# Order of VectorE's and GpSimd's work around the W and K streams, and of the last part, in a layer of RWKV attention and FP4 feed-forward

## The diff under test

On VectorE `head_stats` is cut in two: `head_sums` (the `bn_stats` of the rows) stays where it was, and the combination follows after `head_norm`, behind the W, K and V streams. On GpSimd `y_scale` goes behind the additions to W and K, and `head_rstd` behind the addition to V. In `finish`, ScalarE's copy of row 2's transposed hidden values (`hidden(step, 2)`) goes ahead of `hidden_abs` of row 3 and `affine`, and VectorE's `ffn_round` of row 3 goes ahead of `gated`. The output of a chunk is stored in two parts: rows 0 to 2 once the attention is added, row 3 once its feed-forward is.

```diff
             def store(step):
                 sp.wait_ge(s_att, through(step))
+                sp.dma_start(out_v[step, :, 0:B - 1], ot[:, 0:B - 1]).then_inc(s_store, 16)
                 sp.wait_ge(s_fo, through(step, 4))
-                sp.dma_start(out_v[step], ot).then_inc(s_store, 16)
+                sp.dma_start(out_v[step, :, B - 1:B], ot[:, B - 1:B]).then_inc(s_store, 16)
...
-            sp.wait_ge(s_store, 16 * CHUNKS)
+            sp.wait_ge(s_store, 32 * CHUNKS)
...
                 silu(step, 7)
+                hidden(step, 2)
                 hidden_abs(step, 3)
                 affine(step)
-                hidden(step, 2)
                 hidden(step, 3)
...
-            def head_stats(step):
+            def head_sums(step):
                 v.wait_ge(s_xl[step % XBUFS], through(step // XBUFS, 16))
                 if later(step):
                     v.wait_ge(s_xn, before(step))
                 for b in range(B):
                     v.bn_stats(lnst[:, b, :], xl[:, step % XBUFS, b, :]).then_inc(dve_own, dve_did.one())
+
+            def head_stats(step):
                 v.wait_ge(dve_own, dve_did.total())
                 combine(lnst, lns, C, LN_EPS, sign=-1).then_inc(s_lnvar, 1)
...
-                    v.wait_ge(s_store, before(step, 16))
+                    v.wait_ge(s_store, before(step, 32))
...
                 add_state(prev)
                 if step + 1 < CHUNKS:
-                    head_stats(step + 1)
+                    head_sums(step + 1)
                 ffn_product(prev, 5)
                 stream(step, W_MIX, 0, pair[0])
                 stream(step, K_MIX, 1, pair[1])
...
                 ffn_round(prev, 2)
                 head_norm(step)
+                if step + 1 < CHUNKS:
+                    head_stats(step + 1)
                 decay_tree(step)
...
                 ffn_scale(step, 3)
+                ffn_round(step, 3)
                 gated(step)
-                ffn_round(step, 3)
                 add_down(step, 2)
...
                 if not tail:
+                    head_sums(step + 1)
                     head_stats(step + 1)
...
             v.wait_ge(s_pinit, 1)
+            head_sums(0)
             head_stats(0)
...
                 y_centre(prev)
+                add_x_decay(step)
+                add_x(step, K_MIX, 1)
                 y_scale(prev)
+                scale_hidden(prev, 2)
+                add_x(step, V_MIX, 2)
                 if step + 1 < CHUNKS:
                     head_rstd(step + 1)
-                add_x_decay(step)
-                add_x(step, K_MIX, 1)
-                scale_hidden(prev, 2)
-                add_x(step, V_MIX, 2)
                 add_x(step, R_MIX, 3)
```

## What the kernel has to compute

```python
xn  = layernorm(x)
# attention: 5 mixes (W, K, V, R, G) of each token with the one before it
dxa = shifted(xn) - xn
miu = lambda_ + tanh((xn + dxa * miu_x) @ A_lora) @ B_lora       # 5 of them
w_in, k_in, v_in, r_in, g_in = xn + dxa * miu
k, v, r, g = k_in @ Wk.T, v_in @ Wv.T, r_in @ Wr.T, silu(g_in @ Wg.T)
w = td_miu + tanh(w_in @ td_A) @ td_B
y = wkv6(r, k, v, exp(-exp(w)), u)            # a recurrence over the tokens
att = (groupnorm(y) * gamma + beta) * g @ Wo.T
# feed-forward: inputs and weights rounded to FP4 in blocks of 16
h   = silu(q(xn) @ q(w_gate).T) * (q(xn) @ q(w_up).T)
out = x + att + q(h) @ q(w_down).T
```

## Where the time went without the edit

| what | value |
|---|---|
| median of 3 runs | 720.76 us (719.9 to 721.91) |
| the profiled execution: its own time / its span | 721.44 us / 719.6 us |
| busy: TensorE (PE) / VectorE (DVE) / ScalarE (ACT) / GpSimd (POOL) | 89% / 80% / 44% / 36% |
| the chain that ended last: PE / DVE / POOL / issue | 69% / 16% / 5% / 4% |
| mean granted TensorE clock, share of full | 0.947 |

### Profiler output for the unedited kernel

How to read it: one execution, slowest core, us unless ns; L and a number is a source line. 1 busy time by engine, 2 the same in 40 slices (tenths; PEclk the granted TensorE clock), 3 DMA queues, 4 the chain that set the end, 5 groups by cost and what they waited for, 6 DMA issues and landing times.

```text
span 719.6 us, 16569 instructions
## 1 busy us (share of the span) xinstructions
PE 642.0 (89%) x7034; PEld 465.0 (65%) x7034; DVE 575.5 (80%) x919; ACT 314.7 (44%) x578; POOL 261.2 (36%) x160
## 2 busy tenths in 40 slices
PE   1358699899989999899989999899999999999977
PEld 0124587467946688377855688477865688576965
DVE  1479889887897789977898788987798878887782
ACT  1205365353826336262736426272645437352621
POOL 2154225531362414731262413731254312741150
PEclk9959899899998999899998999899998999999997
DMA  7300000000000100000000000001000000000000
GB/s 208 119 0 1 1 3 2 0 29 32 4 0 1 31 32 1 1 28 4 32 0 1 30 32 2 0 1 32 32 0 1 1 32 3 1 0 3 32 0 29
DMA packets 13545, 13.74 MB, mean 19 GB/s; under 512 B 1504, under 2 KB 13216, under 8 KB 13472
## 3 DMA queue, kind: packets, MB, share of 16 engines
q1 hardware_dynamic: 13472, 12.70, 5.5%
HBM read 8.50 MB, written 4.19 MB: 18 GB/s over the span
## 4 chain that ended last, share of the span: by engine, by line
PE 69%; DVE 16%; POOL 5%; issue 4%; SPq 2%; ACT 2%; DMA 1%; DVEq 0%; ACTq 0%; POOLq 0%
PE gu L348 14%; PE pair L339 12%; PE ft L381 10%; PE pair L417 7%; PE pair L328 4%; PE pair L447 4%; PE pair L559 4%; PE ft L374 3%; DVE gnst L1149 2%; PE pair L459 2%; PE pair L468 2%; DVE rk_all L1096 2%; DVE lns L979 2%; DVE lns L976 1%; POOL xx L1336 1%
## 5 line engine op out<-in xcount | busy, mean ns | idle before, releaser
L1347 POOL TENSOR_TENSOR raw<-hv,hsc 128x704 f32<-128x704 f32 x32 | 44.4, 1387 | 166.1 <-DVE hv L953 166.1
L381 PE MATMUL ft<-wdn,raw 128*128 128x256 f32 (+1 forms) x384 | 98.4, 399 | 4.5 <-ACT raw L767 3.9
L1341 POOL TENSOR_TENSOR xx<-xx,xnt 128x1024 f32<-128x1024 f32 x32 | 75.9, 2373 | 71.9 <-DVE xx L1030 71.9
L339 PE MATMUL pair<-xx,wproj 128*128 128x512 f32 x192 | 98.9, 670 | 0.6 <-POOL xx L1341 0.6
L348 PE MATMUL gu<-wgu_hi,xqt_hi 128*128 128x352 f32 x256 | 90.4, 353 | 1.7 <-DVE hv L1045 1.7
L381 PEld LDWEIGHTS ft<-wdn,raw 128*128 128x128 f32 (+1 forms) x384 | 70.1, 193 | 29.0 <-issue 10.9
L348 PE MATMUL gu<-wgu_hi,xqt_lo 128*128 128x352 f32 x256 | 83.3, 325 | 0.0
L348 PE MATMUL gu<-wgu_lo,xqt_hi 128*128 128x352 f32 x256 | 83.2, 325 | 0.0
L339 PEld LDWEIGHTS pair<-xx,wproj 128*128 128x128 f32 x192 | 40.7, 218 | 58.3 <-issue 58.3
L1096 DVE TENSOR_TENSOR rk_all<-rk_all,dt 128x1024 f32<-128x1024 f32 x48 | 58.9, 1227 | 23.5 <-PE pair L417 23.2
L740 ACT ACTIVATE sg<-gu 128x352 f32<-128x352 f32 x64 | 29.7, 464 | 89.8 <-PE gu L348 88.2
(11 more groups left out here) (152 smaller groups left out, 1272.5 us busy)
## 6 DMA issues: line engine op xcount, KB each, us to landing
xl<-in_x SPq DMA_DIRECT2D x8, 512.0 KB, 3.8
out<-raw SPq DMA_DIRECT2D x8, 512.0 KB, 2.8
raw<-in_w_gu SPq DMA_DIRECT2D x1, 1408.0 KB, 9.5
wproj<-in_w_proj SPq DMA_DIRECT2D x1, 1280.0 KB, 6.3
raw<-in_w_dn SPq DMA_DIRECT2D x1, 704.0 KB, 10.1
wblora<-in_b_lora SPq DMA_DIRECT2D x10, 32.0 KB, 1.9
walora<-in_w_lora SPq DMA_DIRECT2D x1, 160.0 KB, 3.1
wtdb<-in_td_b SPq DMA_DIRECT2D x2, 64.0 KB, 2.5
```

The source lines that it names most:

```text
L339: mm = pe.matmul(to[:, h * N:(h + 1) * N], wproj[:, w, k, h * P:(h + 1) * P], xx[:, f, k, :], start=(k == 0), stop=(k == HALVES - 1))
L381: mm = pe.matmul(dn, hxt[0:w, t, :], wdn[0:w, t, :], start=(t == 0), stop=(t == KT - 1))
L1341: pool.tensor_tensor(x3, x3, xnt0, ALU.add).then_inc(s_xx, 1)
L1347: pool.tensor_tensor(blocked(hx[:, b % 2, :]), row_blocks(b), bcast(hsc[:, b % 2, 0, :], BLOCK), ALU.mult).then_inc(s_hx, 1)
```

## Timing with the edit

The kernel now needs 5.4% less time.

The changed kernel takes 682.1 us (median; 681.06 to 682.88) where the kernel before takes 721.34 us (719.9 to 722.4) in the same comparison. The ratio is 0.9458, with a 95% interval of 0.9442 to 0.9474: 39 us less, 5.4% faster.

What follows compares the result with a forecast made beforehand. TensorE was taken to bound the steady step except where it waits for the mixed input W. Savings of 30 (six steps), 1 (last front) and 4.5 (last part, store) summed to 35.5 us: 685 us predicted, range 677 to 699.

Steps and rivals of the forecast that it cites:

- The wait for W: Steady step, TensorE ahead of W's first matmuls: W ready before TensorE wants it, so the 2.20 us idle go.
- The clock: Steady step, behind the idle stretch: granted clock holds instead of 0.50, saving about 1.6 + 1.2 us on projection and mix.
- The room for what was moved: Steady step: VectorE waits later for the decays anyway; ScalarE needs the next statistics only some 20 us on.
- the way to a slower kernel: Late statistics hold VectorE or ScalarE, output projection waits over 5 us a step, giving 724 us; slower had chance 0.03.
- The last part: After the steps: row 2's down projection starts nearly 3 us earlier, maybe twice as fast; 4.5 us with the smaller store.
- the smaller last store: End of the last part: the smaller last store saves half a microsecond.
- 30 + 1 + 4.5: Savings in us: six steady steps at 5.0 each, the last front without statistics, and the last part with its store.

## Review

### Why the prediction was right, and which terms were off

The main cause is the order of the streams: that part of the change alone takes the kernel from 721.2 to 685.2 us. In each steady step TensorE waited for one serial path: on VectorE the statistics of the next chunk, then the W and K streams; on GpSimd the scaling of the output and a root, then the additions to W and K. The change takes those pieces out of the path. A step fell from 82.14 to 76.43 us. The kernel before with two useless matmuls in TensorE's idle stretch, and all waits for GpSimd left, took 79.63 us a step, and this splits the 5.71 us: 2.51 is the clock that no longer falls, 3.20 the waiting.

**The wait for W, booked as 2.2 us a step: too small.** The prediction saw that GpSimd's additions could start right after the centring and not some 3.5 us later, but booked only the 2.20 us that TensorE stood still ahead of W's first matmul. TensorE follows GpSimd through three additions in a row, W's halves and K, and what ends the waiting is the last. In the kernel before these two lines of the timeline bound it:

```profile
371.18 3.05 PE L381 MATMUL ft<-wdn,raw 128*128 128x256 f32 x12
...
377.46 2.17 POOL L1341 TENSOR_TENSOR xx<-xx,xnt 128x1024 f32<-128x1024 f32 x1
```

The last addition ended 5.4 us after the down projection that TensorE does just before, and 2.2 us after it in the changed kernel: the 3.2 us. Here the stall in front of one matmul was less than the shift of the path, since the same engine feeds the next matmuls too.

**The clock, booked as 2.8 us a step: right in kind, slightly too large.** Behind the idle stretch the granted clock was 0.50, the 1.2 GHz level, from W's matmuls until well into K's projection, which took 5.08 us; now it stays at 1.00, the 2.4 GHz level, and the projection takes 3.67. The two useless matmuls show that this follows from TensorE's standing still: together 1.98 us long, they keep the clock at 1.00 in all six steps, with VectorE and GpSimd in their old order. The prediction added up what the slow matmuls would gain; at full clock some of that is spent waiting for GpSimd (0.58 and 0.41 us in the kernel with the useless matmuls), hence 2.5 and not 2.8.

**The two moves together.** With the scaling put back ahead of the additions the kernel takes 695.6 us, with the statistics put back ahead of the streams 690.2 us. At full clock each costs 1.5 to 1.6 us a step, and 25.6 and 31.0 of the 39 us remain. What is left of the idle stretch, 0.5 to 0.6 us ahead of W, was followed by a high clock in most steps: in the profiled executions in four of six with the scaling put back, and in all six with the statistics.

**The room for what was moved: right, but not by as much as said.** VectorE combines the statistics at 368.29 in a stretch in which it used to wait for the decays. The root and the product on GpSimd end at 371.0, and ScalarE uses them at 372.56. The prediction had spoken of some 20 us until they are needed; 1.5 us were left of it, since they were moved back by most of that. The scaling ends at 362.0, and its transposes start at 364.4. Nothing waited, so the way to a slower kernel (over 5 us of new waiting a step) did not occur.

**The last part, booked as 4.5 us: it gave 3.3 in the profiled execution.** The down projection of the batch's row 2 runs at full clock as foreseen, 3.05 us in place of 5.54. But TensorE then stands still for 2.13 us, until GpSimd has scaled row 3; in this execution the clock falls behind that stretch, and the output projection takes 5.1 us where it took 3.5, both by the chain of waits. Here the low clock moved on rather than vanished. That is not bound to happen: with only the scaling, or only the statistics, of the steps put back, the last part is the same, the same 2.13 us are followed by clock 1.00, and the last part gave 5.0 us (36.0 in place of 41.0). The scaling itself took 2.29 us (1.38 before), beside VectorE's product with the gate, which the new order puts at the same time. The last part ends 2.2 us sooner by its last addition, and the smaller last store gives 1.1 us where half of one was booked. Why the clock fell behind this stretch in one trace and not in the other two is not shown.

The sum was 30 + 1 + 4.5 = 35.5 us; by the spans it is 33.5 + 1.6 + 3.3, together 38.5. The term of the wait, 3.2 in place of 2.2 us in six steps, was 6 us too low; the clock and the last part, booked nearly 2 and 1.2 us too high, made up for half of that. That 685 us came so near to 682.1 is in part this luck.

### What to carry to other kernels

Where TensorE stands still for about two microseconds in every step, read the granted clock behind the stretch before pricing it: here the slow matmuls cost nearly as much again as the waiting (2.5 and 3.2 us). A few matmuls that nobody reads, put into the stretch, tell the two apart. When a piece of work leaves a serial path between two engines, book how far the last product of that path moves, not the first stall that the trace shows.

### What the runs showed of the hardware that was not expected

Tiny operations on VectorE waited out whole operations of GpSimd. Lines of the kernel before, centring and scaling on GpSimd, and what ran beside each on VectorE:

```profile
369.77 1.91 POOL L1358 TENSOR_TENSOR yy<-yy,gns 128x1024 f32<-128x1024 f32 x1
371.76 1.90 POOL L1363 TENSOR_TENSOR yy<-yy,gns 128x1024 f32<-128x1024 f32 x1
...
369.94 1.76 DVE L976 TENSOR_SCALAR lns<-lns 128x4 f32<-128x4 f32 x1
...
371.80 1.87 DVE L979 SCALAR_TENSOR_TENSOR lns<-lns 128x4 f32<-128x4 f32 x1
```

The `tensor_scalar` on four numbers per partition took 1.76 us beside GpSimd's centring, and the `scalar_tensor_tensor` on four numbers 1.87 us beside its scaling; in the changed kernel, with nothing beside them, they take 0.17 and 0.16 us. The Trainium skill says in "SBUF — State Buffer", section "Who interferes with whom", that GpSimd shares a pair of ports with VectorE, which VectorE's instructions need if they run in a two-port mode or read two inputs from SBUF; whichever instruction issues first holds the pair to its end, and the other engine is blocked. The trace agrees: both end with the GpSimd operation beside them, to within 0.03 us.

Equal idle stretches need not have equal effects on the clock. In the last part, 2.13 us in front of the same matmuls were followed by clock 0.50 in the trace of the changed kernel and by 1.00 in two others. With the scaling put back, TensorE stood still for 0.6 us and again for 0.57 us in front of the same matmuls in every step, and K's projection took 3.67 us in four steps but 4.87 and 6.32 in the other two. With the statistics put back the runs spread from 688.7 us at a mean clock of 0.980 to 694.6 us at 0.968. The Trainium skill's "TensorE: Matmul & The Clock Gate", section "What's actually happening", states that the window over which the chip watches TensorE's activity is free-running, that is, it does not restart with the kernel. That would fit, but no run here shows that window itself.
